# A decoder layer stack in f32: rounded parts for the gate and up products of expert steps 1 to 4, and expert step 10 in another order

### What does this kernel compute?

```python
output = _expert_ffn(x, Ws1, Wsg, Ws2)                 # shared expert
gate_probas = jax.nn.softmax(x @ gate_w + gate_b, axis=-1)
_, topk_idxs = jax.lax.top_k(gate_probas + biases, 3)
topk_probas = topk_probas / jnp.sum(topk_probas, axis=-1, keepdims=True)
for e in range(7):                                      # routed experts
    w_e = jnp.sum(topk_probas * (topk_idxs == e), axis=-1)
    output = output + _expert_ffn(x, W1[e], Wg[e], W2[e]) * w_e[..., None]
# _expert_ffn(x, w1, wg, w2) = silu(x @ w1) * (x @ wg) @ w2
```

### Which lines change?

Two things are changed. The steps that work from rounded parts are 1 to 4 and 10 to 13. For steps 1 to 4 ScalarE copies the rounded weights and tokens as before, but VectorE makes the low parts, at the position of `w_split` in the list (after the first `up` of the step before) and of `x_split(0)` (after `route(0)`, ahead of step 0). And step 10 is no longer woven; its steps are written out in an order in which `gate_rows` stands ahead of the first gate, `q_split` and `gate_scan` ahead of the first `up`, MX tile 7 at the end, and `w_split(11)` after `out(19)`.

```diff
-SPLIT_STEPS = range(10, 14)
+EARLY_SPLIT, LATE_SPLIT = range(1, 5), range(10, 14)
+SPLIT_STEPS = (*EARLY_SPLIT, *LATE_SPLIT)
...
-    plan += st("ln_out", 2) + st("score", 22, 23) + st("clamp", 16, 17, 18, 19) + st("xt", 0) + st("route", 0)
+    plan += st("ln_out", 2) + st("score", 22, 23) + st("clamp", 16, 17, 18, 19) + st("xt", 0) + st("route", 0) + st("x_split", 0)
...
-    plan += expert(8, 5) + weave(expert(9, 6), first[:3] + [[]] + first[3:5]) + weave(expert(10, 7), first[5:])
+    plan += expert(8, 5) + weave(expert(9, 6), first[:3] + [[]] + first[3:5])
+    plan += st("q_high", 1) + st("gate_rows", 0) + st("gate", 20) + st("q_split", 0, 1) + st("out", 18) + st("gate_scan", 0) + st("up", 20)
+    plan += st("accumulate", 18) + st("gate_decay", 0) + st("gate", 21) + st("gate_split", 0) + st("up", 21) + st("mx_turn", 6)
+    plan += st("gate_place", 0) + st("out", 19) + st("w_split", 11) + st("accumulate", 19) + st("mx_quantise", 7) + st("mx_grids", 7)
...
+        w_high_early = [nc.alloc_sbuf_tensor_at(f"w_high_{over}", [P, 8, P], F32R, offset=place[over])[:, :, :] for over in ("dexp", "gtmp")]
+        x_high = [tok_r[:, TH * n:TH * n + TH, :].rearrange("p i d -> p (i d)").rearrange("p (c t) -> p c t", c=KC)
+                  for n in range(2)]
+        x_low = [sb_rounded("x_low0", [P, KC, HALF], "wdT")[:, :, :],
+                 nc.alloc_sbuf_tensor_at("x_low1", [P, KC, HALF], F32R, offset=place["parts"] + 2 * 3 * HALF * 2)[:, :, :]]
...
             def gate(w):
...
+                if k in EARLY_SPLIT:
+                    pe.wait_ge(s["w_low_early"], EARLY_SPLIT.index(k) + 1)
+                    pe.wait_ge(s["x_low_ready0"], 1)
+                if k in LATE_SPLIT:
+                    pe.wait_ge(s["w_low_late"], LATE_SPLIT.index(k) + 1)
+                    pe.wait_ge(s["x_low_ready1"], 1)
...
+            def x_split(n):
+                if n == 1:
+                    return
+                v.wait_ge(s["x_high_ready"], 1)
+                v.tensor_tensor(x_low[0], xnT[:, :, 0:HALF], x_high[0].bitcast(F32), ALU.subtract).then_inc(s["x_low_ready0"], 1)
...
+            def w_split(k):
+                if k in LATE_SPLIT:
+                    return
+                v.wait_ge(s["w_high_ready"], SPLIT_STEPS.index(k) + 1)
+                raw = wexp[:, k % WR, 0:2, :, :].rearrange("p j c d -> p (j c d)").rearrange("p (q o) -> p q o", o=P)
+                low = wexp_r[:, k % WR, 0:2, :, :].rearrange("p j c d -> p (j c d)").rearrange("p (q o) -> p q o", o=P)
+                v.tensor_tensor(low, raw, w_high_of(k).bitcast(F32), ALU.subtract).then_inc(s["w_low_early"], 1)
```

More of the change, by code:

```diff
@@ L394, in flamingo_layers @@
         w_high = [probs_r[:, q, :, 384:512] for q in range(2)]
-        x_high = tok_r[:, TH:NT, :].rearrange("p i d -> p (i d)").rearrange("p (c t) -> p c t", c=KC)
-        x_low = nc.alloc_sbuf_tensor_at("x_low", [P, KC, HALF], F32R, offset=place["parts"] + 2 * 3 * HALF * 2)
+        w_high_early = [nc.alloc_sbuf_tensor_at(f"w_high_{over}", [P, 8, P], F32R, offset=place[over])[:, :, :] for over in ("dexp", "gtmp")]
[3 more added lines that the diff above has]
+                 nc.alloc_sbuf_tensor_at("x_low1", [P, KC, HALF], F32R, offset=place["parts"] + 2 * 3 * HALF * 2)[:, :, :]]
+        w_high_of = lambda k: (w_high_early if k in EARLY_SPLIT else w_high)[k % 2]
         bank = ctx_.enter_context(nc.psum_tensor("bank", [P, 8, 512], F32))
@@ L693, in w_split @@
             def w_split(k):
-                gp.wait_ge(s["w_high_ready"], k - SPLIT_STEPS[0] + 1)
+                if k in EARLY_SPLIT:
+                    return
+                gp.wait_ge(s["w_high_ready"], SPLIT_STEPS.index(k) + 1)
                 raw = wexp[:, k % WR, 0:2, :, :].rearrange("p j c d -> p (j c d)").rearrange("p (q o) -> p q o", o=P)
                 low = wexp_r[:, k % WR, 0:2, :, :].rearrange("p j c d -> p (j c d)").rearrange("p (q o) -> p q o", o=P)
-                gp.tensor_tensor(low, raw, w_high[k % 2].bitcast(F32), ALU.subtract).then_inc(s["w_low_ready"], 1)
+                gp.tensor_tensor(low, raw, w_high_of(k).bitcast(F32), ALU.subtract).then_inc(s["w_low_late"], 1)
             def q_split(u):
@@ L901, in half_hidden @@
                     else:
-                        high = w_high[k % 2][:, 4 * bk + 2 * kk + m, :]
+                        high = w_high_of(k)[:, 4 * bk + 2 * kk + m, :]
                         low = wexp_r[:, k % WR, bk, kk, P * m:P * m + P]
-                        terms = [(high, x_high[:, kk, :]), (high, x_low[:, kk, :]), (low, x_high[:, kk, :])]
+                        terms = [(high, x_high[n][:, kk, :]), (high, x_low[n][:, kk, :]), (low, x_high[n][:, kk, :])]
                     for q, (lhs, rhs) in enumerate(terms):
@@ L1730, in _ @@
                          v_project=v_project, tanh=tanh, clamp=clamp, normalise=normalise, wo=wo, delta_in=delta_in, delta_root=delta_root,
-                         delta_mid=delta_mid, delta_out=delta_out, route=route, route_rank=route_rank, route_weigh=route_weigh, up=up, accumulate=accumulate, mx_quantise=mx_quantise, mx_grids=mx_grids,
+                         delta_mid=delta_mid, delta_out=delta_out, route=route, route_rank=route_rank, route_weigh=route_weigh, up=up, x_split=x_split, w_split=w_split, accumulate=accumulate, mx_quantise=mx_quantise, mx_grids=mx_grids,
                          q_split=q_split, gate_rows=gate_rows, gate_scan=gate_scan, gate_split=gate_split,
```

23 lines of the change are left out of this document (12 added, 11 removed).

### What does the profiler show before the change?

How to read it: one execution, slowest core, us unless ns; L and a number is a source line. 1 busy time by engine, 2 the same in 40 slices (tenths; PEclk the granted TensorE clock), 3 DMA queues, 4 the chain that set the end, 5 groups by cost and what they waited for, 6 DMA issues and landing times. The chain is left out here.

```text
span 463.9 us, 6609 instructions
## 1 busy us (share of the span) xinstructions
PE 381.3 (82%) x2288; PEld 240.1 (52%) x2288; DVE 341.2 (74%) x833; ACT 155.4 (33%) x229; POOL 139.7 (30%) x158
## 2 busy tenths in 40 slices
PE   7899788999999989999945999996955389660665
PEld 3576456645556546655633777763632167430334
DVE  4488338677536999598798667679985966789895
ACT  3456525324312112412351333322116354240331
POOL 4009900058330333535343235033312120021230
PEclk9999999599999999999995999999879599976776
DMA  8810000013302232325974630980001870000001
GB/s 279 246 56 1 9 2 1 2 38 110 103 0 69 90 91 79 104 89 136 217 127 104 122 93 1 174 121 0 2 0 35 128 89 2 0 2 11 12 24 45
DMA packets 33713, 32.67 MB, mean 70 GB/s; under 512 B 3876, under 2 KB 32784, under 8 KB 33680
## 3 DMA queue, kind: packets, MB, share of 16 engines
q1 hardware_dynamic: 31088, 28.99, 27.8%
q0 software_dynamic: 992, 1.68, 1.1%
q10 hardware_dynamic: 1600, 1.57, 1.1%
HBM read 28.04 MB, written 4.19 MB: 69 GB/s over the span
## 5 line engine op out<-in xcount | busy, mean ns | idle before, releaser
L906 PE MATMUL bank<-xnT,wexp 128*128 128x512 f32 x192 | 90.9, 612 | 3.6 <-DVE wT L1510 3.6
L906 PEld LDWEIGHTS bank<-xnT,wexp 128*128 128x128 f32 x192 | 36.0, 194 | 39.5 <-issue 33.3
L932 PE MATMUL bank<-wexp,wT 128*128 128x256 f32 x192 | 50.8, 389 | 2.1 <-DVE x L1521 2.0
L1195 ACT ACTIVATE silu_sb<-bank 128x512 f32<-128x512 f32 x32 | 19.1, 597 | 89.9 <-PE bank L906 89.8
L1388 DVE TENSOR_SCALAR probs<-probs,hi 128x512 f32<-128x512 f32 x64 | 33.8, 580 | 15.8 <-ACT probs L1145 15.7
L584 POOL TENSOR_TENSOR mxraw<-mxraw,mx_grid 128x512 f32<-128x512 f32 x12 | 15.3, 1273 | 91.3 <-DVE mx_grid L1555 91.3
L599 POOL TENSOR_TENSOR mx_grid<-parts,bl 128x1024 bf16<-128x1024 fp8e4 x9 | 17.2, 1910 | 83.8 <-DVE parts L1713 83.8
L1145 ACT ACTIVATE probs<-bank 128x1024 f32<-128x1024 f32 x32 | 32.2, 1026 | 30.0 <-PE bank L818 29.9
L932 PEld LDWEIGHTS bank<-wexp,wT 128*128 128x128 f32 x192 | 35.4, 193 | 13.0 <-issue 9.0
L1073 PE MATMUL bank<-ctx,wexp 128*128 128x512 bf16 x64 | 23.0, 515 | 17.7 <-DVE wexp L1722 8.4
L818 PE MATMUL bank<-qrep,krep 32*128 32x256 f32 x256 | 33.9, 393 | 2.2 <-ACT probs L1145 1.2
(11 more groups left out here) (272 smaller groups left out, 801.4 us busy)
## 6 DMA issues: line engine op xcount, KB each, us to landing
wexp<-in_L_ffn_W SPq DMA_DIRECT2D x28, 256.0 KB, 4.3
krep<-part_dram SPq DMA_DIRECT2D x32, 128.0 KB, 6.1
qrep<-part_dram SPq DMA_DIRECT2D x32, 128.0 KB, 4.8
wexp<-in_L_ffn_Wg SPq DMA_DIRECT2D x14, 256.0 KB, 4.7
part_dram<-parts POOLq DMA_DIRECT2D x4, 384.0 KB, 3.0
part_dram<-parts SPq DMA_DIRECT2D x4, 384.0 KB, 3.1
x<-in_x ACTq DMA_DIRECT2D x2, 512.0 KB, 7.4
ctx<-in_ctx SPq DMA_DIRECT2D x2, 512.0 KB, 7.2
```

The source lines that it names most:

```text
L906: mm = pe.matmul(bank[:, bk, :], lhs, rhs, start=(kk == 0 and q == 0), stop=(kk == KC - 1 and q == len(terms) - 1))
L932: mm = pe.matmul(bank[:, 2 + pair, D * t:D * t + D], hid[k % 2][m][:, col:col + P], wexp[:, k % WR, 2, m, :], start=(m == 0), stop=(m == 1))
L1195: act.activation(silu_sb[:, w % 2, :], bank[:, 0, :], ACT.Silu if direct else ACT.Tanh, scale=1.0 if direct else 0.5).then_inc(s["sigmoid_ ...
```

### How long did it take before?

| | us |
|---|---|
| median of 3 runs (lowest, highest) | 468.32 (468.19, 469.24) |
| the profiled execution, its own time | 465.75 |
| span of that execution in the profile | 463.9 |
| TensorE matmul busy | 381.3 (82%) |
| TensorE weight loads busy (beside the matmuls) | 240.1 (52%) |
| VectorE busy | 341.2 (74%) |
| ScalarE busy | 155.4 (33%) |
| GpSimd busy | 139.7 (30%) |
| mean granted TensorE clock, share of full | 0.912 |

### Faster or slower?

The kernel now needs 1.5% less time.

The changed kernel takes **461.0 us** (median of 4 runs, 460.32 to 462.42) against 468.71 for the kernel before in the same session (468.19 to 469.24): a ratio of 0.9846, 95% interval 0.9817 to 0.9875, so 1.5% faster. The prediction was 460.2. The profiled execution took 461.51 us with a span of 459.7.

The account below looks back on a forecast made before the run. TensorE was taken to bound most stages, VectorE 147 to 169 us, with TensorE waiting 11.5 us in step 10. Early parts +0.6 and reorder -8.7 sum to -8.1 us, from 468.32 to 460.2 us; range 457.5 to 463.5.

Parts of the forecast that it names:

- Third gate product: Near 104 us, TensorE starts this product 1.65 us later, behind VectorE's early subtractions; bounds 0 and 3.7.
- Lead at step 3 and at `out` 8: Step 3 starts 1.4 us early; VectorE's full stretch from 147 to 169 us leaves 1.0 at `out` 8.
- The clock behind it: After a gap of about 3.2 us ahead of `out` 8, half clock loses TensorE 1.6 us; bounds 0 and 5.
- Part 1: Products of steps 1 to 4 from rounded parts: -1.0 + 1.6 = +0.6 us, not -5.8.
- "wrong" mark: Signs against the forecast: lead over 3 us at 169, low clock over 5 us after it, or lead lost between 258 and 320.
- Step 10: Its new order, walked operation by operation, starts `out` 20 at 249.5 instead of 258.21: -8.7 us, bounds -12 and -4.
- rival 2: The reorder pays half: low clock after the gap before 234.4, or `gate_place` waiting behind `w_split` 11; 464.9 us, chance 0.17.
- The rule on the shared port: GpSimd's 1.2 us operations around 98 to 118 could hold early subtractions: up to 1.2 us more, 461.4.
- Savings in full: Early savings of 5.8 us on TensorE all count: 453.8 us; with a partial version at 457 to 458.6, chance 0.15.
- Pays half: The same claim as rival 2: step 10's reorder gives -4 with +0.6 from the early steps, 464.9 us, chance 0.17.
- Slower by the clock: Long low clock after the gaps before `out` 8 and gate 21: 472.3 us, deciding from 19.4 us on, chance 0.07.
- early enough: In step 10, SP's query store (231.2 for 233.8) and the load of MX tile 9 were taken to come in time.

Follow-up runs that it names:

- the run with steps 1 and 2: The changed kernel with early rounded parts only in steps 1 and 2 instead of 1 to 4: 458.34 us, ratio 0.9813 to the kernel before.
- the kernel with both fillers: The changed kernel plus 14 unused bf16 TensorE products ahead of `out` 8 and 14 more ahead of gate 21: 459.14 us, ratio 0.9829 to the kernel before.
- the first fillers alone: The changed kernel plus 14 unused bf16 TensorE products of 128x512 ahead of `out` 8 only: 455.66 us, ratio 0.9715 to the kernel before.

### Why was the prediction right, and where its terms were off?

The sum, 8.1 us off 468.3, came out at 7.7 off 468.7. That the reorder brings the gain and the early parts nothing is shown by the two runs of one part each. That the number is this close is in part luck: the ratio of the reorder alone gives 5.8 us (3.6 to 8.1), less than the 8.7 of the sum, and the early parts alone give -0.1 (-1.5 to 1.2) for +0.6. The two misses go opposite ways. Term by term:

- **Added work.** VectorE's total grew by 5.9 us, for 6.1. The five subtractions themselves took 7.2 (1.23, 1.23, 2.17, 1.37 and 1.22): one was held by GpSimd, and other operations lost less to it than before.
- **Third gate product.** Mis-sized: 0.4 + 1.24 = 1.65 us later was predicted, 0.66 measured. The step that was off is that the subtraction's 1.24 us were put on the path whole behind a VectorE that was busy up to it. The gate product shows 0.23 us of idle time and not the 1 to 2 expected. The bound 0 to 3.7 held.
- **Lead at step 3 and at `out` 8.** 1.4 predicted at step 3 (its own terms, 2.9 less 1.65, give 1.25), 1.89 measured at the last `wo` ahead of it; 1.0 predicted at `out` 8, 1.34 measured. That VectorE's full stretch decides is right: the gap grew from 2.0 to 3.0, 5.8 us of freed TensorE time became 1.3, and taking the subtraction of step 4 off VectorE gave `out` 8 another 1.1.
- **The clock behind it.** Right in kind, and its size depends on the execution. Predicted were 1.6 us for 3.2. Four profiles have the 3.0 us gap without fillers: 3.4 us of low clock cost 1.35 and 1.54, 6.8 us cost 2.85 and 2.81. The gap of 3.56 us was the right neighbour. But that a gap of 2.0 is safe, as the prediction took from the kernel before, held in five of six profiles and not in the sixth (3.4 us, 1.5 lost). Part 1 came to 0.0 (alone) and +1.5 (in the changed kernel) for the +0.6 predicted; the text's "wrong" mark of over 5 us of low clock was passed there.
- **Step 10.** In the run with steps 1 and 2 the walk can be laid beside the profile, both counted from T2 (219.86 before):

```
                     predicted   steps 1 and 2   changed kernel
gate 22                 22.0        22.05            24.68
first exponent          23.7        23.55            26.13
out 20                  29.6        29.64            30.99
```

  With the clock full up to gate 22 and 3.4 us of low clock behind it, -8.7 is what this run gave. The changed kernel had 6.8 us of low clock ahead of gate 22, which the prediction named (rival 2) and did not put into the sum. By the table of step 10 above this is a matter of the execution and not of the early steps: the products of gate and up 21 and `mx_turn` ran at half clock, VectorE's `up` of half step 21 ended 1.3 us late, ScalarE's copy for step 11 stands behind the one of `mx_turn`, and so GpSimd's subtraction came late and gate 22 started 2.6 us late. `gate_place` met that subtraction in both kernels (3.88 us each, 1.8 without it), the case that the prediction had taken.
- **What follows.** Right: the lead at `out` 26 is that at `out` 20 (5.93 and 5.91).
- **The two profiles** differ by 4.2 us of span and not 8.1: T0 came 2.5 us late in the one after, part 1 lost 1.5 for 0.6, part 2 won 7.4 for 8.7, and 0.8 came back behind `out` 26. The medians, over four runs, agree with the prediction better than this pair of profiles does.
- **The rule on the shared port.** The Trainium skill (SBUF — State Buffer, section "SBUF: two separate sides") has the one that starts first hold the pair for its whole instruction. The trace agrees, whichever was first: the subtraction for step 2 started 0.12 us behind GpSimd's 1.20 us operation and took 2.17 in place of 1.22, and GpSimd's operation of 103.50, behind the subtraction for step 1, took 2.22. TensorE was busy for all of 113 to 118, so the extra 1.2 us on the total that the prediction gave by this rule did not come.
- **Rivals.** Savings in full (453.8) fell with the gap of 3.0 us. "Pays half" fell, though its cause was at work. Slower by the clock fell: 13.6 us of low clock behind the two gaps, under the 19.4 from which it decides. What none named is the limit that comes next, the query store and load: I called them "early enough". With the exponent 23.55 us or more behind T2 the score never waited for them, with 23.51 or less it always did, for 1.0 to 2.95 us.

### What carries over to other kernels?

A microsecond taken off TensorE in a stretch where VectorE is full is worth what VectorE's own stretch moves, and the gap it opens can cost as much again in clock: make such a change only in as many steps as the second engine has room for (two here, not four, by the leads at T2). Writing the order out by hand around the one long wait was worth more than cheaper products. Where profiles of one kernel differ ahead of the change, count from the last landmark that the change can't reach. Before a difference between two profiles is put down to an edit, see whether the clock fell in the same places in both: here the same gap was followed by 0, 3.4 or 6.8 us of low clock. And look at each queue behind the wait that is removed: here three limits stood within 2 us of each other (the product's bank, the low part of step 11, the query load).

### What was not expected of the hardware?

- In the score products TensorE was busy 9.51 of 10.2 us in the low stretch of the kernel before and 16.15 of 17.2 in the one after, at a granted clock of 0.5. The stretch was 3.4 us long in two of fourteen profiled executions, 10.2 in two, 13.7 in four and 17.1 in six, and T0 lay between 82.1 and 86.4. What decides it was not tried.
- The same gap was followed by low clocks of different length. Ahead of `out` 8: 3.0 us by 3.4, 3.4, 6.8 and 6.8 us; 2.0 us by none in five profiles and 3.4 in one. The 3.3 us ahead of gate 21: by 6.8 us in five, 3.4 in one and none in three.
- In the kernel with both fillers the clock was low for 24 us much later, from 349 to 373, where the others show 13.7. Counted from T0, the lead falls from 10.2 us at `out` 20 to 5.7 at the turn of MX tokens; with the first fillers alone it stays (12.1 and 12.4).
